# A two-layer graph kernel on eight cores: the stores of layer 1 in 448 rows, the extra head loaded and computed earlier, and a lead of 62 units

## The chip, the cores and the metric

The kernel runs on the 8 cores of one Trainium2 chip, each core with its own program stream on the same code and its own share of the data. The time is that of the slowest core, in microseconds (us) on the device. Each core has TensorE (PE, matrix products; PEld is its weight load), VectorE (DVE), ScalarE (ACT), GpSimd (POOL) and SyncE (SP), which here only issues DMAs; ScalarE issues DMAs too, in order between its own instructions.

## The reference, cut to what matters

```python
# layer 0: h = relu(layernorm(x));  x = x + relu(D^-1/2 (adj + I) D^-1/2 h W)
# layer 1:
h = jnp.maximum(_layernorm(x), 0.0)
q = (h @ Wq.T).reshape(d, n, hd)      # n = 3327 nodes, d = 128 heads, hd = 8
k = (h @ Wk.T).reshape(d, n, hd)      # the reshape cuts the flat rows anew:
v = (h @ Wv.T).reshape(d, n, hd)      # a head is 3327 rows of 8 in the flat order
a = jnp.einsum('dnh,dmh->dnm', q, k) * d ** -0.5
a = jax.nn.softmax(a + adj + adj, axis=2)
out = jnp.einsum('dnm,dmh->dnh', a, v).reshape(n, hd * d)
x = x + out @ Wo.T
```

There are 128 attention heads over 3327 nodes, each with keys and queries of 8 numbers, and the adjacency added twice to the scores. Heads 16 c to 16 c + 15 belong to core c.

## The kernel before, in words

A core keeps 16 heads in two groups of 8 (`GH`), and a first row tile (128 rows) of a 17th head, the *extra head*, since the flat rows of its outputs reach into it.

*Layer 0 and the projection.* `first_sync`, `first_scalar`, `first_vector`, `first_tensor` and `first_gpsimd` (lines 209 to 441) load the core's adjacency rows, build the degrees, multiply, and add to x. Then h2, the layer norm of 4 tiles (`NW`) of 128 rows, is transposed (L428) and multiplied by the weights in 32 products of 384 columns (L441, two instructions each). `zeros(n)` (L391) multiplies a tile of zeros into a spare bank n times: 3 ahead of the layer 0 update (L423), 10 behind it, 3 ahead of the projection. ScalarE rounds q and k to 16 bits (L309), VectorE makes the rest in a second 16-bit plane (L385) and copies v (L387).

*The stores to DRAM.* `store_planes(t)` (L235) writes q and k of tile t as 16 planes each of 256-byte pieces, `store_values(t)` (L240) writes v in rows of 4 KB. There are `KEPT` = 442 rows of 128 entries: three tiles of 128 and a last one of 58. A plane in DRAM has `GP` = `KEPT` x 128 entries. SyncE stores tiles 0 and 1, ScalarE tiles 2 and 3, in this order, with adj0 (1.66 MB, rows 0 to 127 of the adjacency) between the planes and the values. All heads of the first group lie in tiles 0 and 1; the extra head lies in the last tile.

*The maxima.* Softmax needs row maxima. They are swept in `UNITS` = 1352 units: 26 blocks of 256 queries with 52 units each (`XB`). In a unit TensorE multiplies queries by 1024 keys for a head (`maximum`, L665, into X; L663 for the keys' end `mk_end`, every 13th unit from unit 4), and VectorE adds the adjacency and takes the maximum (`sweep`, L637; L634 for the keys' end, which GpSimd reduces in `max_end`). X has two buffers, so TensorE is at most two units ahead. After a block VectorE reduces (L611), GpSimd splits the maxima in planes, VectorE turns them (L617), SyncE stores them (L529) and `load_maxima` loads them into q_blk (L911, L912). For the first block this comes at units 53 to 59.

*The lead.* `LEAD` = 64 units of maxima are run before the attention loop. Among them lies the extra head (`extra_products`, `extra_scores`, `extra_weights`): its scores in 7 chunks at units `XU` = 24 on (TensorE L866, VectorE L828), one exponential on ScalarE (L838) once its bias stands, 26 transposes from unit `XV` = 37 on (L875), copied by ScalarE (L841), and 26 products with v from `XP` = 45 on (L882). Its keys and queries are loaded by ScalarE's queue in `extra_loads` (L809 to L812), its values in `extra_values` (L818). ScalarE's queue also issues the loads of v_pad for the first group (`group_values`, L788) and k_res (`group_keys`, L778 to L782) between its own instructions. `WARM` puts 2 or 3 matmuls of zeros (L1174) behind each unit from unit 50 on.

*The loop.* It has 1352 steps, each `b x 0 y 1`: four products with values (L1163) from step 12 on (`HELD`), a unit of maxima in two halves (x, y), and two fills of scores (0, 1; `scores`, L1143), each followed by an exponential on ScalarE (L1063). Every fourth step ScalarE copies a block of adj_key into S as the scores' bias (L1085). So the last 64 steps have no unit of maxima. SyncE's instructions for step p stand in `tick(p)`, in order: loads of adj_row for the units, adj_key, queries, maxima, and at the change from group 0 to group 1 (about step 650 to 700) eight loads of k_res in one step for each of three pieces, and eight of v_pad in eight steps. After the loop the heads are gathered and multiplied by Wo.

Of the kernel before, what the change touches and what calls it, by code (L numbers as in the profile page):

```python
# [6 lines left out]
P = 128  # L7
# [3 lines left out]
def graph_layers_kernel(nc, n_nodes, n_heads_all, x_own, adj_own, adj, adj_keys, w0, wqkv, wo, ahead_behind, own_next, out):  # L11
# [21 lines left out]
    NW = 4  # L33
# [13 lines left out]
    WB = 2 * QB  # L47
    NBL = NP // QB
    JB = NT // 2
    LEAD = 64  # L50
    ORDER = ("bx0y1",) * 24
    CYCLE = len(ORDER)
    TURN = sum(step.count("x") for step in ORDER)
# [3 lines left out]
    CLOSED, TURNED, STORED, LOADED = 1, 3, 4, 7  # L57
    DEFER = 2

    WARM = {u: 2 if u < 58 else 3 for u in range(50, LEAD)}  # L60

    AK, QR = 5, 8
    PIECES = ((0, 8), (8, 18), (18, 26))

    KR, XR = 60, 40

    KEPT = -(-((HEADS + 1) * N + 1) // P)
    GP = KEPT * P

    HALF_SCALE = float(F) ** -0.5 / 2  # L70
# [39 lines left out]
    def wait(eng, sem, value):  # L110
        eng.wait_ge(sem, value)

    with ExitStack():
# [6 lines left out]
        with ExitStack() as shared:  # L120
# [272 lines left out]
            def first_tensor(pe):  # L393
# [21 lines left out]
                        turn.then_inc(s_ht, 1)  # L415
                last.then_inc(s_ag, 1)
                pe.wait_ge(s_mz, 8)
                zeros(3)
                pe.wait_ge(s_w0, 16)
                pe.wait_ge(s_wb, 2)  # L420
                pe.wait_ge(s_agc, 2)
                for t in range(NW):
                    last = nc.tensor.matmul(small[:, t * F:(t + 1) * F], aggs[:, t * P:(t + 1) * P], w0s[:], start=True, stop=True)  # L423
                last.then_inc(s_u, 1)
                zeros(10)
                for t in range(NW):
                    pe.wait_ge(s_h2, t + 1)
                    last = nc.tensor.transpose(turned[:, t * P:(t + 1) * P], h2[:, t, :], eye[:])  # L428
                last.then_inc(s_h2t, 1)
                zeros(3)  # L430
                pe.wait_ge(s_wc, 2)
                for t in range(NW):
                    for g in range(G):
# [80 lines left out]
            def first_loads(eng, rg, ahead):  # L514

                if ahead:
                    max_keys(eng, 0, 0, [rg])
                    max_queries(eng, 0, 0, 0, [rg])
                else:
                    max_keys_end(eng, 0, [rg])  # L520
                    max_keys(eng, 0, 1, [rg])
                    max_queries(eng, 0, 1, 1, [rg])
                    max_keys(eng, 0, 2, [rg])
# [145 lines left out]
            with ExitStack() as c4:  # L669
# [99 lines left out]

                step_of = {u: p for p in range(-LEAD, CYCLES * CYCLE + AFTER) for u in range(unit_at(p), unit_at(p + 1))}  # L770

                def group_keys(eng, g, piece):

                    r0, r1 = PIECES[piece]
                    cols = slice(r0 * P, r1 * P)
                    for rg in range(2):
                        base = 64 * rg
                        eng.dma_start(k_res[base:base + 16, :, cols], k_pairs[0:16, ds(g * 4, 4), rg, cols]).then_inc(s_kr[piece], 16)  # L778
                        eng.dma_start(k_res[base + 16:base + 32, :, cols], k_pairs[0:16, ds(g * 4, 4), rg, cols]).then_inc(s_kr[piece], 16)
                        n = 3 + rg  # L780
                        eng.dma_start(k_res[base + 32:base + 48, 4 - n:4, cols], k_pairs[0:16, ds(g * 4, n), 1 - rg, cols]).then_inc(s_kr[piece], 16)
                        eng.dma_start(k_res[base + 48:base + 56, 4 - n:4, cols], k_pairs[0:8, ds(g * 4, n), 1 - rg, cols]).then_inc(s_kr[piece], 16)  # L782

                def group_values(eng, g, piece, heads=range(GH)):

# [4 lines left out]

                CHUNKS = [(a, min(WB, NP - a)) for a in range(0, NP, WB)]
                TURNS = [(a, min(4, NT - a)) for a in range(0, NT, 4)]
                XU, XV, XP, QN = 24, 37, 45, LEAD - 18


                BIAS_MOVES = (UNITS - LEAD) // 4 + 6
# [6 lines left out]
                    return S[j % 3][:], adj_key[j % AK][:]  # L803

                def extra_loads(sp):
                    for t in range(NW // 2, NW):
                        wait(sp, s_oqk[t], 32)
                    wait(sp, s_sp, 32)
                    sp.dma_start(qx[0:8, :], q_extra[0:8, 0:P]).then_inc(s_xi, 16)  # L809
                    sp.dma_start(qx[8:24, :], q_extra[0:16, 0:P]).then_inc(s_xi, 16)  # L810
                    sp.dma_start(kx[0:16, :], k_extra[0:16, :]).then_inc(s_xi, 16)
                    sp.dma_start(kx[16:24, :], k_extra[0:8, :]).then_inc(s_xi, 16)  # L812

                def extra_values(sp):
                    for t in range(NW):
                        wait(sp, s_ov[t], 16)
                    wait(sp, s_vx, 1)
                    sp.dma_start(vx[:, :, 0:H], v_heads[:, :, HEADS, :]).then_inc(s_xv, 16)  # L818

# [66 lines left out]
                with nc.Block() as block:  # L886
                    @block.sync
                    def _(sp):
# [46 lines left out]
                        def tick(p):  # L935
# [26 lines left out]
                            for g in (p // (4 * JB * NBL), p // (4 * JB * NBL) + 1):  # L962
                                if g < 1 or g >= NG:
                                    continue
                                for piece, (r0, r1) in enumerate(PIECES):
                                    j = JB * (NBL * g - 1) + r1 // 2 - 1
                                    if p == 4 * j + 15:
                                        fills_done(j)
                                        group_keys(sp, g, piece)
                                    late = p - (AFTER + 2 * rank_of(j, 1) + 3)  # L970
                                    if late == 0:
                                        wait(sp, s_pv, 4 * rank_of(j, 1) + 4)
                                    if 0 <= late < GH:
                                        group_values(sp, g, piece, [late])
# [7 lines left out]
                        for t in range(NW // 2):  # L982
                            wait(sp, s_oqk[t], 32)
                        first_loads(sp, 0, True)
                        first_loads(sp, 0, False)
                        wait(sp, s_t, 1)
                        for t in range(NW // 2):
# [68 lines left out]
                    def _(act):  # L1056
# [6 lines left out]
                            nc.scalar.activation(prob[born(j, d // 4) % QR][:, d % 4, :], S[b][:], ACT.Exp, scale=2.0).then_inc(s_e[b], 1)  # L1063

                        first_scalar(act)
                        for t in range(NW // 2, NW):
                            store_planes(act, t)
                        act.dma_start(adj0[:], adj[0:P, :]).then_inc(s_xi, 16)
                        for t in range(NW // 2, NW):
                            store_values(act, t)  # L1070
                        extra_loads(act)
                        act.wait_ge(s_vz, 3)
                        for t in range(NW // 2):
                            act.wait_ge(s_ov[t], 16)
                        group_values(act, 0, 0)
                        extra_values(act)
                        extra_weights(act)
                        act.wait_ge(s_z, 3)
                        for j in range(3):
# [42 lines left out]
                    def _(pe):  # L1122
# [42 lines left out]
                            done.then_inc(s_pv, count)  # L1165

                        first_tensor(pe)
                        pe.wait_ge(s_vo, G * NW)
                        for u in range(LEAD):
                            maximum(pe, u, 1)  # L1170
                            maximum(pe, u, 0)
                            extra_products(pe, u)
                            for _ in range(WARM.get(u, 0)):
                                nc.tensor.matmul(S[2][:], warm[:, 0:P], warm[:], start=True, stop=True)  # L1174
# [4 lines left out]
                        for c in range(CYCLES):  # L1179
                            fill, unit, due = 2 * CYCLE * c, LEAD + TURN * c, 2 * (CYCLE * c - HELD)  # L1180
                            for letter in "".join(ORDER):
                                if letter in "01":
                                    scores(fill)
                                    fill += 1
                                elif letter in "xy":
                                    maximum(pe, unit, 1 if letter == "x" else 0)
                                    unit += letter == "y"
                                else:
                                    due += quarters(letter)
                                    while end < min(due, 2 * STEPS) and (end == 0 or end % (8 * JB) or fill >= ended + DEFER):  # L1190
                                        n = min(due - end, 2)
                                        part_values(end // 4, end % 4, n)
                                        end += n
                                        if end % (8 * JB) == 0:
                                            ended = fill
# [146 lines left out]
```

## Time and profile before

| | |
|---|---|
| median of 3 runs | 1952.92 us (1952.01 to 1954.22) |
| the profiled execution's own time | 1949.0 us |
| its span (first to last instruction, slowest core) | 1947.2 us |
| spans of the eight cores | 1934.4 to 1947.2 us |
| TensorE busy | 1764.2 us (91% of the span) |
| VectorE busy | 1750.9 us (90%) |
| ScalarE busy | 1645.8 us (85%) |
| GpSimd busy | 1233.7 us (63%) |

A row of the timeline has the start, the duration, the engine (SPq and ACTq are the DMA issues of SyncE and ScalarE), the line of the kernel, the operation, what it writes and reads, and in brackets how long the engine had been idle and what ended that. A row of groups has the count, the busy time, the mean of one in ns, the idle time ahead of them and what ended it. A row of windows has the stretch, its length, the busy time and count of PE, PEld, DVE, ACT and POOL, the granted clock of TensorE as a share of 2.4 GHz, the mean busy share of the 16 DMA engines, and GB/s.

### The profile page before, as it was taken

Reading aid. Unit: us, or ns where it says so; the run is one execution under the profiler, and the core shown is the slowest. Engines: PE = TensorE matmul, PEld = TensorE weight load, DVE = VectorE, ACT = ScalarE, POOL = GpSimd, SP = SyncE. Lnnn points to the kernel's source line nnn. Section 1 sums busy time; section 2 is a strip of 40 time slices with the busy share of each in tenths; the row PEclk is TensorE's granted clock in tenths of the full one; section 3 lists DMA queues with packets and bytes.
Section 4 is the critical chain, followed back from the end, with each engine's and each line's share of the span. In section 5 each row is a group of like instructions: output and inputs, shape, how many; then the busy total and the mean of one; then the engine's idle time right before and its main releaser. Section 6 shows DMA issues by size and latency. Waiting matters only on the chain. (4 is left out here: it accounts for less than half of the span.)

```text
span 1947.2 us, 49722 instructions; the slowest of 8 cores (1934.4 to 1947.2 us)
## 1 busy us (share of the span) xinstructions
PE 1764.2 (91%) x19608; PEld 707.4 (36%) x19608; DVE 1750.9 (90%) x2887; ACT 1645.8 (85%) x3180; POOL 1233.7 (63%) x1859
## 2 busy tenths in 40 slices
PE   3447389999999999999999989999999999999997
PEld 3113023333333433334333433343333333333334
DVE  5877699999999999999999989999999999999913
ACT  3113017999999999999999989999999999999995
POOL 5324646677766777677766766677767777677700
PEclk9557568999999999999999999999999999999999
DMA  9994686443444434444464774443444334333231
GB/s 283 345 341 111 159 129 131 124 120 102 129 126 121 111 113 131 118 120 118 120 133 137 128 163 117 125 123 98 133 125 115 116 115 133 114 119 116 81 98 27
DMA packets 247913, 261.42 MB, mean 134 GB/s; under 512 B 96644, under 2 KB 220157, under 8 KB 244095
## 3 DMA queue, kind: packets, MB, share of 16 engines
q1 hardware_dynamic: 220285, 249.02, 45.7%
q10 hardware_dynamic: 27394, 9.22, 2.8%
q8 instruction: 153, 2.51, 0.5%
q14 instruction: 81, 0.66, 0.1%
HBM read 249.92 MB, written 8.25 MB: 133 GB/s over the span
## 5 line engine op out<-in xcount | busy, mean ns | idle before, releaser
L637 DVE CUSTOM_DVE_ANT_0 swept<-X,adj_row 128x1024 f16<-128x1024 f32 x1248 | 1462.1, 1221 | 38.3 <-PE X L665 31.2
L1063 ACT ACTIVATE prob<-S 128x512 f32<-128x512 f32 x2704 | 1402.8, 594 | 23.3 <-PE S L1143 11.7
L1163 PE MATMUL O<-prob,v_pad 128*32 128x256 f32 x10816 | 865.4, 392 | 19.3 <-ACT o_sb L1094 19.3
L1143 PE MATMUL S<-q_blk,k_res 60*128 60x256 f16 x5408 | 865.5, 274 | 10.2 <-ACT S L1085 5.0
L665 PE MATMUL X<-mk,mq 40*128 40x512 f16 x2496 | 764.1, 392 | 22.8 <-DVE m_part L637 17.7
L596 POOL TENSOR_TENSOR sums<-sums 128x512 f32<-128x512 f32 (+4 forms) x520 | 315.8, 607 | 366.6 <-DVE sums L634 331.9
L665 PEld LDWEIGHTS X<-mk,mq 40*128 40x128 f16 x2496 | 228.6, 94 | 554.2 <-DVE m_part L637 357.4
L598 POOL TENSOR_SCALAR sums<-sums 128x512 f32<-128x512 f32 (+4 forms) x520 | 364.2, 700 | 45.5
L1143 PEld LDWEIGHTS S<-q_blk,k_res 60*128 60x128 f16 x5408 | 308.3, 95 | 132.7 <-ACT prob L1063 98.0
L1163 PEld LDWEIGHTS O<-prob,v_pad 128*32 128x32 f32 x10816 | 213.4, 108 | 309.9 <-issue 282.6
L601 POOL TENSOR_TENSOR sums<-sums 128x512 f32<-128x512 f32 (+3 forms) x416 | 288.9, 694 | 34.8
L1085 ACT ACTIVATE S<-adj_key 128x512 f32<-128x512 f32 x325 | 195.7, 602 | 15.5 <-DMA adj_key<-in_adj_keys 5.3
L634 DVE TENSOR_TENSOR sums<-X,adj_end 128x1024 f32<-128x1024 f32 x104 | 126.4, 1215 | 4.5 <-PE X L663 1.1
L1023 POOL TENSOR_SCALAR q_blk<-q_blk 24x768 f16<-24x768 f16 (+1 forms) x50 | 122.3, 2446 | 7.7 <-DMA q_blk<-q_planes 3.6
L322 DVE TENSOR_REDUCE deg<-row 128x1 f32<-128x3328 f32 x26 | 94.1, 3619 | 28.4 <-DMA row<-in_adj_own 28.3
L407 PE MATMUL agg<-adj_win,hn 128*128 128x512 f32 x52 | 48.3, 1039 | 63.3 <-ACT hn L291 63.3
L637 DVE DVE_READ_ACCUMULATOR2_ANT m_part<- 128x1 f32 x1248 | 103.4, 83 | 0.0
L291 ACT ACTIVATE hn<-xs,h_bias,h_scale 128x128 f32<-128x128 f32 x26 | 12.5, 492 | 95.5 <-POOL h_bias L274 95.5
L663 PE MATMUL X<-mk_end,mq 40*128 40x256 f16 x416 | 63.9, 278 | 3.3 <-DMA mk_end<-k_planes 2.0
L268 POOL TENSOR_SCALAR deg<-deg 128x1 f32<-128x1 f32 x26 | 7.7, 296 | 84.9 <-DVE deg L322 84.8
L838 ACT ACTIVATE scored<-scored,m_bias 128x3328 f32<-128x3328 f32 x1 | 3.1, 3069 | 60.5 <-DVE m_bias L834 60.5
L1112 DVE COPY S<-adj_key 128x512 f32<-128x512 f32 x10 | 6.9, 695 | 49.8 <-ACT prob L1063 49.8
(109 smaller groups left out, 468.8 us busy)
## 6 DMA issues: line engine op xcount, KB each, us to landing
adj_key<-in_adj_keys SPq DMA_DIRECT2D x338, 256.0 KB, 3.9
adj_row<-in_adj SPq DMA_DIRECT2D x156, 512.0 KB, 3.9
row<-in_adj_own SPq DMA_DIRECT2D x26, 1664.0 KB, 11.2
adj_end<-in_adj SPq DMA_DIRECT2D x52, 128.0 KB, 2.1
mq<-q_planes SPq DMA_DIRECT2D x50, 64.0 KB
out_planes<-o_sb SPq DMA_DIRECT2D x192, 9.0 KB
q_blk<-q_planes SPq DMA_DIRECT2D x78, 32.0 KB
k_res<-k_planes SPq DMA_DIRECT2D x15, 128.0 KB
```

Of the source, the lines that this page charges most:

```text
L322: nc.vector.reduce_sum(deg[:, t:t + 1], row[t % RB][:], AX.X).then_inc(s_deg, 1)
L596: nc.gpsimd.tensor_tensor(high, high, low, ALU.subtract).then_inc(s_lx, 1)
L598: nc.gpsimd.tensor_scalar(high, high, 0.0, None, ALU.max).then_inc(s_lx, 1)
L601: nc.gpsimd.tensor_tensor(low, low, high, ALU.add).then_inc(s_lh, 1)
L634: nc.vector.tensor_tensor(sums[i % 2][:], X[u % 2][:].rearrange("p a (b m) -> p (a b) m", m=LC), adj_end[t][:].unsqueeze(1).to_broadcast(( ...
L637: nc.vector.tensor_tensor_reduce(out=swept[u % 2][:], in0=X[u % 2][:], in1=adj_row[gi % 3][:].rearrange("p (a b) -> p a b", a=2), scale=1. ...
L665: done = nc.tensor.matmul(X[u % 2][:, rg, :], mq[x % 3][base:base + XR, d, t * P:(t + 1) * P], mk[c][base:base + XR, d, :], start=True, st ...
L1023: nc.gpsimd.tensor_scalar(rows, rows, -1.0, None, ALU.mult).then_inc(s_qn, 1)
L1063: nc.scalar.activation(prob[born(j, d // 4) % QR][:, d % 4, :], S[b][:], ACT.Exp, scale=2.0).then_inc(s_e[b], 1)
L1085: nc.scalar.activation(*bias_ready(act, j + 3), ACT.Copy).then_inc(s_b[j % 3], 1)
L1143: done = nc.tensor.matmul(S[b][:, t * QB:(t + 1) * QB], k_res[base:base + KR, d // 2, (2 * s + t) * P:(2 * s + t + 1) * P], q_blk[n % 2][b ...
L1163: done = nc.tensor.matmul(O[32 * d:32 * d + 32, 0:QB], v_pad[:, 2 * s + t, 4 * q + d, :], prob[born(j, q) % QR][:, d, t * QB:(t + 1) * QB] ...
```

## The change

- `KEPT` is rounded up to a multiple of 16: 448 rows, so the last tile has 64 rows and a plane 57,344 entries.
- ScalarE stores the planes of tile 3 first, then loads adj0, stores tile 3's values, loads the extra head's q and k (waiting for tile 3 alone), then stores tile 2, then loads the extra head's values (waiting for tile 3 and for GpSimd's memset of vx), and only then the first v_pad.
- The extra head's scores begin at unit 16, transposes at 27, products at 40.
- `LEAD` is 62; the matmuls of zeros behind the units begin at 46, with 3 from 53.
- `zeros` counts are 4, 20 and 7, and in the loop's first 12 steps two matmuls of zeros into O stand ahead of each x.
- SyncE loads both halves of the keys' end, ahead of the other keys that it loads second.
- TensorE's wait for all v copies (`s_vo`) stands ahead of unit 1.
- At the change of groups `group_keys` issues one of its eight parts a step.

```diff
-    LEAD = 64
+    LEAD = 62
-    WARM = {u: 2 if u < 58 else 3 for u in range(50, LEAD)}
+    WARM = {u: 2 if u < 53 else 3 for u in range(46, LEAD)}
-    KEPT = -(-((HEADS + 1) * N + 1) // P)
+    KEPT = -(-((HEADS + 1) * N + 1) // (16 * P)) * 16
-                zeros(3)
+                zeros(4)
...
-                zeros(10)
+                zeros(20)
...
-                zeros(3)
+                zeros(7)
...
                 else:
-                    max_keys_end(eng, 0, [rg])
                     max_keys(eng, 0, 1, [rg])
...
-                def group_keys(eng, g, piece):
+                def group_keys(eng, g, piece, parts=range(8)):
...
-                XU, XV, XP, QN = 24, 37, 45, LEAD - 18
+                XU, XV, XP, QN = 16, 27, 40, LEAD - 18
...
                 def extra_loads(sp):
-                    for t in range(NW // 2, NW):
-                        wait(sp, s_oqk[t], 32)
+                    wait(sp, s_oqk[NW - 1], 32)
...
                 def extra_values(sp):
-                    for t in range(NW):
-                        wait(sp, s_ov[t], 16)
+                    wait(sp, s_ov[NW - 1], 16)
...
-                                    if p == 4 * j + 15:
+                                    part = p - (4 * j + 15)
+                                    if part == 0:
                                         fills_done(j)
-                                        group_keys(sp, g, piece)
+                                    if 0 <= part < 8:
+                                        group_keys(sp, g, piece, [part])
...
                         first_loads(sp, 0, True)
+                        max_keys_end(sp, 0)
                         first_loads(sp, 0, False)
...
                         first_scalar(act)
-                        for t in range(NW // 2, NW):
-                            store_planes(act, t)
+                        last = NW - 1
+                        store_planes(act, last)
                         act.dma_start(adj0[:], adj[0:P, :]).then_inc(s_xi, 16)
-                        for t in range(NW // 2, NW):
-                            store_values(act, t)
+                        store_values(act, last)
                         extra_loads(act)
+                        store_planes(act, last - 1)
+                        store_values(act, last - 1)
+                        extra_values(act)
...
                         group_values(act, 0, 0)
-                        extra_values(act)
                         extra_weights(act)
...
-                        pe.wait_ge(s_vo, G * NW)
                         for u in range(LEAD):
+                            if u == 1:
+                                pe.wait_ge(s_vo, G * NW)
                             maximum(pe, u, 1)
...
                                 elif letter in "xy":
+                                    if letter == "x" and unit - LEAD < HELD:
+                                        pe.wait_ge(s_xoc, 1)
+                                        for _ in range(2):
+                                            nc.tensor.matmul(O[:], warm[:, 0:P], warm[:], start=True, stop=True)
                                     maximum(pe, unit, 1 if letter == "x" else 0)
```

## Rows read from the trace of the kernel before

**Rows 1.** The cores: span and mean granted clock.
```profile
core 7: 1947.2 us, clock 0.943
```
**Rows 2.** Groups of lines, ScalarE, 320 to 1100 us.
```profile
L1063 ACT ACTIVATE prob<-S 128x512 f32<-128x512 f32 x1308 | 678.7, 594 | 6.1 <-PE S L1143 0.4
```
**Rows 3.** The timeline of VectorE, the first two sweeps.
```profile
198.46 1.23 DVE L637 CUSTOM_DVE_ANT_0 swept<-X,adj_row 128x1024 f16<-128x1024 f32 x1 [1.53 <-PE X L665]
...
199.61 1.22 DVE L637 CUSTOM_DVE_ANT_0 swept<-X,adj_row 128x1024 f16<-128x1024 f32 x1
```
**Rows 4.** Groups of lines, VectorE, 198 to 300 us.
```profile
L637 DVE CUSTOM_DVE_ANT_0 swept<-X,adj_row 128x1024 f16<-128x1024 f32 x59 | 69.3, 1220 | 4.4 <-PE X L665 4.3
L634 DVE TENSOR_TENSOR sums<-X,adj_end 128x1024 f32<-128x1024 f32 x5 | 6.1, 1221 | 1.2 <-PE X L663 1.1
...
L828 DVE CUSTOM_DVE_ANT_0 scored<-S,adj 128x512 f32<-128x512 f32 (+1 forms) x7 | 4.5, 649 | 16.1 <-PE S L866 16.1
```
**Rows 5.** The timeline of TensorE, the extra head's first scores.
```profile
243.63 0.60 PE L866 MATMUL S<-kx,qx 24*128 24x512 f16 x1 [16.93 <-DMA kx<-k_planes]
```
**Rows 6.** The timeline of ScalarE's DMA issues, 210 to 252 us.
```profile
210.45 9.44 ACTq L235 DMA_DIRECT2D k_planes<-qk_parts  x1
219.91 7.81 ACTq L1068 DMA_DIRECT2D adj<-in_adj  x1
...
231.66 0.53 ACTq L812 DMA_DIRECT2D kx<-k_planes  x1
232.31 19.20 ACTq L788 DMA_DIRECT2D v_pad<-v_rows  x8
```
**Rows 7.** Windows: first tiles' stores, the last tile's, adj0.
```profile
184.00:188.00 4.00, 3.28 (x11) 1.76 (x10) 3.64 (x12) 3.15 (x9) 1.42 (x1) 1.00 0.97 218
...
216.00:220.00 4.00, 2.25 (x10) 0.37 (x8) 4.00 (x7) 0.00 (x0) 3.12 (x11) 0.50 0.16 37
...
230.00:236.00 6.00, 0.00 (x0) 0.00 (x0) 0.00 (x0) 0.00 (x0) 0.88 (x4) 0.50 0.97 264
```
**Rows 8.** The timeline of GpSimd, the memset of vx.
```profile
220.18 0.29 POOL L1052 MEMSET vx<- 128x234 f32 x1
```
**Rows 9.** Line 788: durations of an issue, min/median/max in ns.
```profile
L788 SPq DMA_DIRECT2D v_pad<-v_rows x35: 411/580/9192, 297.9 to 1154.7; - x35
```
**Rows 10.** The timeline of ScalarE, the extra head's exponential.
```profile
256.77 3.07 ACT L838 ACTIVATE scored<-scored,m_bias 128x3328 f32<-128x3328 f32 x1 [60.50 <-DVE m_bias L834]
```
**Rows 11.** The timeline of TensorE around the zeros, 156 to 169 us.
```profile
156.84 1.49 PE L391 MATMUL pj<-warm 128*128 128x512 f16 x3
...
159.82 2.35 PE L391 MATMUL pj<-warm 128*128 128x512 f16 x10
165.03 1.10 PE L428 MATMUL turned<-ident,h 128*128 128x128 f32 x4 [2.86 <-DVE h L371]
...
168.22 2.26 PE L441 MATMUL pj<-wT,adj_win 128*128 128x384 f32 x3 [1.44 <-DVE adj_win L380]
```
**Rows 12.** Windows: the first projections.
```profile
168.00:172.00 4.00, 3.78 (x6) 2.16 (x7) 3.46 (x10) 3.27 (x8) 3.94 (x2) 0.50 0.00 0
```
**Rows 13.** The timeline of TensorE, the extra head's products.
```profile
271.80 1.02 PE L882 MATMUL O<-weightT,vx 128*9 128x128 f32 x4
```
**Rows 14.** Windows: the loop's first steps.
```profile
300.00:303.00 3.00, 1.52 (x12) 0.41 (x8) 2.72 (x5) 1.65 (x4) 1.10 (x4) 1.00 0.67 47
...
306.00:310.00 4.00, 3.30 (x19) 1.29 (x20) 3.90 (x8) 2.93 (x6) 2.47 (x2) 0.50 1.04 179
310.00:317.00 7.00, 6.71 (x46) 2.51 (x43) 5.73 (x10) 5.49 (x11) 6.17 (x11) 0.51 0.58 136
```
**Rows 15.** The timeline: the maxima's last load, and the first score.
```profile
294.41 0.59 SPq L912 DMA_DIRECT2D q_blk<-maxima  x1
...
299.65 0.27 PE L1143 MATMUL S<-q_blk,k_res 60*128 60x256 f16 x1 [0.78 <-ACT S L1080]
```
**Rows 16.** Waits of ScalarE: us in total, times, longest.
```profile
ACT S L1085 <- DMA adj_key<-in_adj_keys: 5.3, 3, 3.5
```

More of the change, by code:

```diff
@@ L770, in graph_layers_kernel @@
                 step_of = {u: p for p in range(-LEAD, CYCLES * CYCLE + AFTER) for u in range(unit_at(p), unit_at(p + 1))}
-                def group_keys(eng, g, piece):
+                def group_keys(eng, g, piece, parts=range(8)):
                     r0, r1 = PIECES[piece]
                     cols = slice(r0 * P, r1 * P)
[L776 to L782, printed above, removed]
+                    for part in parts:
+                        rg, kind = divmod(part, 4)
+                        base, n = 64 * rg, 3 + rg
+                        own, others = (k_pairs[0:16, ds(g * 4, m), x, cols] for m, x in ((4, rg), (n, 1 - rg)))
+                        if kind < 2:
+                            rows = slice(base + 16 * kind, base + 16 * kind + 16)
+                            eng.dma_start(k_res[rows, :, cols], own).then_inc(s_kr[piece], 16)
+                        elif kind == 2:
+                            eng.dma_start(k_res[base + 32:base + 48, 4 - n:4, cols], others).then_inc(s_kr[piece], 16)
+                        else:
+                            eng.dma_start(k_res[base + 48:base + 56, 4 - n:4, cols], k_pairs[0:8, ds(g * 4, n), 1 - rg, cols]).then_inc(s_kr[piece], 16)
                 def group_values(eng, g, piece, heads=range(GH)):
```

## The prediction

> **What bounds the kernel now.** I read the cores first, then the groups of lines in the attention loop, then the lead (the 64 units of maxima ahead of it) by groups, timeline and windows. The slowest core is core 7 [rows 1]; all times below are its own. In the loop ScalarE sets the tempo: between 320 and 1100 us its 1308 exponentials (654 steps) have 6.1 us of idle time ahead of them in 780 us [rows 2]. A step is 780 / 654 = 1.19 us there, and all 1352 steps have to be run whatever is done ahead of them. So the loop's length hardly moves with this change, and what can be won is the time at which it begins, about 300 us. In the lead VectorE sets the tempo, with 1.15 us a unit when nothing stops it (the first sweep starts at 198.46, the second at 199.61 [rows 3]), and the reader is to see what stops it: 16.1 us in one piece before the extra head's scores, 4.4 us in small pieces behind X, and 1.1 us at the keys' end [rows 4]. The 16.1 us are TensorE waiting for the extra head's keys kx until 243.63 [rows 5]. The loads were issued only at 231.66, since ScalarE's queue had been stuck in issues, among them 9.44 us for the k planes of the last tile and 7.81 us for adj0 [rows 6]. The windows tell why [rows 7]: full tiles of 128 rows are stored with the DMA engines 97% busy at 218 GB/s, but while the last tile of 58 rows is stored, 16% of them are busy and 37 GB/s move, which is two or three engines out of 16.
>
> **The change part by part** (us; minus is a gain).
>
> *448 rows and the last tile first.* The last tile's planes are 58 x 16 x 256 B x 2 = 0.48 MB, at 37 GB/s 12.8 us; with 64 rows they are 0.52 MB, at 218 GB/s 2.4 us. No row shows a store of 64 rows; the nearest is the full tile of 128, twice as many, so I take its rate, and the other end is 37 GB/s again. The Trainium skill (DMA: Bandwidth & Descriptors, "Why a DMA increments its semaphore by 16 and not by 1") says that a DMA uses the largest number of engines up to 16 that divides its outer dimension: 2 for 58, 16 for 64. The first agrees with the 16% of the trace; by the second the 2.4 us hold, by the same 37 GB/s the stall below would be some 14. Ahead of kx in ScalarE's queue there now lie 0.52 MB of planes, 1.70 MB of adj0 and 0.26 MB of values, and not the third tile's 1.5 MB; beside them SyncE's queue stores 1.05 MB of values and loads 0.5 MB of adj_row. From about 199 (the first issue of planes) that is 4.0 MB and some 0.35 MB of first loads left over, at the 264 GB/s of adj0 [rows 7] 16.5 us: kx lands at 216 to 217. VectorE can use it when unit 16 is swept, at 198.46 + 17 x 1.15 = 218.0, and needs about 1 us from landing to scores. So the stall falls from 16.05 to between 0 and 4, I take 1: **-15.0**. With the narrow rate again it would be about 14.
>
> *What is late next.* On ScalarE the third tile's stores, then vx, then eight loads of v_pad now stand ahead of the exponential of the scores. vx waits for its memset on GpSimd, done at 220.47 [rows 8]; everything behind it on ScalarE waits too: v_pad, the exponential, and through it the transposes of unit 27. The eight issues took 19.20 us [rows 6] with the narrow value store ahead of them in the queue; the same DMA on SyncE's queue has a median of 0.58 us [rows 9], so 4.6. ScalarE is then free between 225.6 and 240.2. The scores and their bias are complete at 218.0 + 1 + 12.4 (from 243.63 to 256.77, less 0.75 for the first scores; [rows 5, 10]) = 231.4, and the transposes have 3.4 us until unit 27 against an exponential of 3.07 [rows 10]. The price is 0 to 9; as the narrow store is gone I go near the low end: **+1.5**.
>
> *Keys' end loaded by SyncE.* Both halves of mk_end are issued ahead of the other keys on SyncE, and ScalarE issues two fewer. The 1.1 us that VectorE waits for it at unit 4 [rows 4] end: **-1.1**; at worst it stays (0). The wait for s_vo moved behind unit 0 I cost at nothing (0 to -0.6): unit 0 also needs queries that land at about the same time.
>
> *Zeros in the projection.* A zero matmul takes 0.43 us at the granted clock of 1.2 GHz (three in 1.49) and 0.215 at 2.4 (ten in 2.35) [rows 11]. The fourth in front of the update stands on the path: +0.4. The ten more need 2.2 us of 2.86 idle, the four more 0.9 of 1.44 [rows 11], so the layer norm on VectorE hides them; without that cover they cost 3. They are there at the place where the clock falls: 0.50 from 168 to 172 [rows 12]. At 2.4 GHz the first projections (0.64 apart) come 0.32 apart, five pairs of them ahead of VectorE's own 0.53 to 0.64 per pair; I get 1.7 earlier for the last of 16 pairs. The planes' stores and the loads behind them follow as far as the DMA engines do. Between +0.4 and -1.7, I take **-1.2**.
>
> *Two units fewer in the lead.* 2 x 1.15 = **-2.3**. The sweeps come back inside the loop, under ScalarE's 1.19 a step. Without that cover 0.
>
> *Extra head earlier, more warm matmuls.* Transposes (units 27 to 39) and products (40 to 52) no longer overlap. Products take 1.02 for a pair at 1.2 GHz [rows 13], with X about 1.5 a unit: 6 x 0.35 = 2.1 lost, then seven units at 1.40 with two zeros: 1.8. Together 3.9 against 4.4 before [rows 4]. From -2 to +3, I take **0**.
>
> *Zeros in the loop's first 12 steps.* The clock there is 1.00 until 303, then 0.50 until 317 [rows 14], and when the value products come ScalarE is busy 5.49 of 7.00 us. TensorE is busy 1.52 of 3.00 at 2.4 GHz, 0.58 a unit; two zeros make it 1.01, inside 1.15. If they hold the clock, 1.0 to 1.5 of ScalarE's idle goes: **-1.0**. If the clock falls all the same, 3.30 of 4.00 busy is 0.94 a unit, with 0.86 of zeros 1.80: 12 x 0.65 = +8.
>
> *Maxima's way.* The last load of maxima is issued at 294.41 and the first score is at 299.65 [rows 15]. The issue takes 0.59 and landing some 2 us, so 2.6 are spare; two units fewer take 2.3, faster units 56 and 57 another 0.5: **+0.3** (0 to +1.5). TensorE waits there in order, with unit 62's second half and VectorE behind it.
>
> *k_res one part a step.* ScalarE waits 5.3 us three times in all for adj_key [rows 16], at the change of heads. The eight issues in a row delay one adj_key by up to 3.5, but all of them are ahead of the next but one, and SyncE issues without a pause there: **-0.5** (0 to -4).
>
> Fewer semaphore waits on ScalarE's queue and the same computation remain; nothing for them. Sum: -15.0 + 1.5 - 1.1 - 1.2 - 2.3 + 0 - 1.0 + 0.3 - 0.5 = -19.3. The profiled execution took 1949.0 (span 1947.2 and 1.8 around it) and would take 1929.7. The median of the runs is 3.9 above it, so 1952.9 - 19.3 = **1933.6**.
>
> **Rivals.**
> 1. *The stall moves.* The exponential waits behind v_pad (+5 beyond my term), or the clock falls under the zeros of the loop (+8), or both. For it: ScalarE's order of issues [rows 6], the fall at 303 [rows 14]. Against it: the queue empties faster without the narrow store. 1938 to 1948.
> 2. *The change does not do what it says.* 64 rows still go to few engines; the stall stays at about 14: 1933.6 + 13 = 1946.6. Against it: 128 rows go to all engines.
> 3. *Slower: the planes' pitch.* With 448 rows a plane is 448 x 128 x 2 = 114,688 B long, a multiple of 16 KB; before it was 113,152 B. Stores and loads that walk across 16 planes then keep their low address bits. If they lose half their rate, the two first tiles (2.1 MB, 9.6 us at 218 GB/s), the first keys and queries (7 us from 190.5 to unit 0) and the last tile cost 9.6 + 7 + 2.4 = +19 and the gain is gone; below half the kernel is slower, at 0.4 of the rate +28.5: 1962. For it: these stores run at the full rate of the engines and have no room [rows 7]. The Trainium skill (DMA: Bandwidth & Descriptors, "Latency and other measured facts") has a slower HBM at large power-of-two row pitches, yet from 2 MiB on, and still 207 GB/s at 512 KiB; by that rule this pitch is harmless, and no trace here shows the new one.
>
> **How the numbers follow.** Forecast 0.72, own range 1925 to 1940; rival 1 0.16; rival 2 0.05; rival 3 0.07. About 0.2% (4 us) is what a measurement tells from no change: faster than 1949 takes the forecast, rival 1, and most of rival 2: 0.90; same 0.04 (what rivals 1 to 3 leave near 1953), slower 0.06. The low end is the likeliest's with all terms at their better ends but one or two (1924); above, up to rival 1's 1944.
>
> **What would show it.** The wait for kx under 4 us [it was 16.93, rows 5] and no window of 16% before it: the main step is right. A wait of 10 us or more: rival 2. ScalarE's exponential of the extra head starting more than 2 us after its bias: rival 1, as would be a clock of 0.5 in the loop's first 12 steps. DMA at under 150 GB/s in the first tiles' stores: rival 3. The forecast is wrong if the loop itself (first exponential to last) changes by more than 4 us, or if it starts later than 285.

## The result: 0.96% slower, and the profile after

The changed kernel took 1973.28 us (median of 10 runs, 1967.85 to 1985.57); the kernel before, run beside it, 1953.74. The ratio is 1.0096 (95% interval 1.0073 to 1.0119): about 19 us slower, where 19 us faster had been forecast. The profiled execution took 1971.47 us. Its slowest core is core 3, from which all rows of after come unless another kernel is named; before is core 7, as in the rows ahead of the prediction. A ratio is to the kernel before as it ran beside that experiment, over the executions in which no die showed a lower granted clock, so it is not the median divided by 1953.74.

```profile
core 3: 1969.7 us, clock 0.942
```

The first table to read is one by stages. It is worked out from the traces: the length of each stage in us on each of the eight cores, then the mean over the cores. "Projection" is the start of the first product to the end of the last; "to kx" the first sweep to the extra head's first scores on VectorE; "to loop" from there to the first exponential of the loop; "first 40" the next 40 exponentials; "rest" from there to the end of the last one. The kernels below "after" are the experiments.

| kernel | projection | to kx | to loop | first 40 | rest of loop | ratio to before (95%) |
|---|---|---|---|---|---|---|
| before | 27.7 | 43.8 | 56.9 | 29.2 | 1590.6 | |
| after | 26.0 | 23.8 | 64.0 | 27.1 | 1625.3 | 1.0096 (1.0073-1.0119) |
| e1: after, lead 64 | 26.1 | 22.3 | 65.0 | 27.0 | 1590.0 | 0.9914 (0.9895-0.9933) |
| e2: before, lead 62 | 28.0 | 43.3 | 55.5 | 29.2 | 1628.8 | 1.0195 (1.0170-1.0220) |
| e3: after, loads two units earlier | 26.0 | 23.4 | 64.6 | 27.0 | 1628.1 | 1.0130 (1.0106-1.0154) |
| e4: after, lead 63 | 26.1 | 22.2 | 64.0 | 27.0 | 1597.4 | 0.9937 (0.9917-0.9956) |
| e5: before, 448 rows | 27.7 | 30.5 | 57.8 | 29.5 | 1590.9 | 0.9931 (0.9912-0.9950) |
| e6: after, way one unit earlier | 26.1 | 22.4 | 64.2 | 27.0 | 1607.5 | 1.0006 (0.9995-1.0017) |
| e7: e1, 442 rows | 26.1 | 38.7 | 64.7 | 27.0 | 1589.8 | 1.0002 (0.9989-1.0016) |
| e9: e1, extra head at unit 20 | 26.1 | 24.1 | 63.6 | 27.0 | 1591.2 | 0.9907 (0.9887-0.9926) |
| e10: e1, no zeros in the loop | 26.1 | 22.2 | 65.7 | 29.6 | 1591.0 | 0.9947 (0.9927-0.9966) |
| e11: e1, old zeros in the projection | 27.6 | 23.2 | 64.6 | 27.0 | 1591.9 | 0.9947 (0.9927-0.9966) |
| e12: e1, k_res eight at once | 26.1 | 23.2 | 65.1 | 27.0 | 1588.2 | 0.9909 (0.9880-0.9938) |

Ahead of the loop the kernel came out faster, though by less than forecast: from the first sweep to the first exponential it takes 87.9 us and not 100.7, so -12.8, where the terms of the prediction for this stretch make -16.6. (The column "to loop" is longer by 7.1 only because the extra head now comes eight units earlier and leaves more of the lead behind it.) The loss is all in one column, the rest of the loop: +34.7 us (1625.3 - 1590.6), in the stage that the prediction had set aside with "hardly moves". The groups of lines of ScalarE from 320 to 1100 us say the same (columns: count | busy, mean ns | idle ahead and what ended it): against [rows 2] it runs 43 exponentials fewer in the same 780 us, with 26.9 us of idle time ahead of them and not 6.1, and TensorE's scores end 20.9 of these.

```profile
L1067 ACT ACTIVATE prob<-S 128x512 f32<-128x512 f32 x1265 | 659.4, 594 | 26.9 <-PE S L1148 20.9
L1090 ACT ACTIVATE S<-adj_key 128x512 f32<-128x512 f32 x159 | 95.7, 602 | 5.1
```

So TensorE is late with S. Its waits over the whole span (us in total, times, longest) have a line that stands in the same list of before with 0.6 us, once:

```profile
PE S L1148 <- issue: 26.5, 24, 2.7
...
PE S L867 <- DMA kx<-k_planes: 5.7, 1, 5.7
```

Twenty-four times, and the loop has 25 changes from one block of 256 queries to the next. "Issue" means that the profile shows no instruction that released it; at these places the matmul is the first that reads the new maxima in q_blk. The timeline of such a place, first before, where this matmul does not wait: the turn on VectorE, the four stores, the four loads, and the block's first score (its second half, L912, stands once).

```profile
726.37 0.24 DVE L617 STREAM_TRANSPOSE m_tr<-m_pln 128x64 f16<-128x64 f16 x1
```

```profile
726.64 1.75 SPq L529 DMA_DIRECT2D maxima<-m_tr  x4
...
729.46 0.61 SPq L911 DMA_DIRECT2D q_blk<-maxima  x1
...
731.30 0.59 SPq L912 DMA_DIRECT2D q_blk<-maxima  x1
```

```profile
734.92 0.38 PE L1143 MATMUL S<-q_blk,k_res 60*128 60x256 f16 x2
```

From the turn to the end of the last issue it is 731.89 - 726.37 = 5.52 us; the score comes 8.55 us after the turn, without idle time. The same block in after, in the same order:

```profile
724.68 0.24 DVE L616 STREAM_TRANSPOSE m_tr<-m_pln 128x64 f16<-128x64 f16 x1
...
734.91 1.23 DVE L636 CUSTOM_DVE_ANT_0 swept<-X,adj_row 128x1024 f16<-128x1024 f32 x1 [3.16 <-PE X L664]
...
736.89 1.23 DVE L636 CUSTOM_DVE_ANT_0 swept<-X,adj_row 128x1024 f16<-128x1024 f32 x1 [0.74 <-PE X L664]
```

```profile
724.96 1.95 SPq L528 DMA_DIRECT2D maxima<-m_tr  x4
...
729.95 0.61 SPq L912 DMA_DIRECT2D q_blk<-maxima  x1
...
731.79 0.59 SPq L913 DMA_DIRECT2D q_blk<-maxima  x1
```

```profile
730.79 0.39 PE L664 MATMUL X<-mk,mq 40*128 40x512 f16 x1
733.87 0.62 PE L1148 MATMUL S<-q_blk,k_res 60*128 60x256 f16 x4 [2.69 <-issue]
```

```profile
734.49 1.08 ACT L1067 ACTIVATE prob<-S 128x512 f32<-128x512 f32 x2 [2.76 <-PE S L1148]
736.48 1.08 ACT L1067 ACTIVATE prob<-S 128x512 f32<-128x512 f32 x2 [0.90 <-PE S L1148]
738.46 1.08 ACT L1067 ACTIVATE prob<-S 128x512 f32<-128x512 f32 x2 [0.90 <-PE S L1148]
```

The reader is to see three things. The way from the turn to the score takes 733.87 - 724.68 = 9.19 us here, and over the 25 blocks 6.9 to 9.2. TensorE works in order, so with the score it holds the other half of the unit (X), and VectorE waits 3.16 us behind it. And ScalarE does not lose 2.76 us once: it loses 0.90 on each of the next two steps. The windows give the reason (last four columns of each line: POOL's busy time, granted clock, DMA share, GB/s):

```profile
725.00:730.00 5.00, 5.00 (x64) 2.12 (x62) 5.00 (x8) 4.94 (x10) 3.65 (x3) 1.00 0.28 60
730.00:733.00 3.00, 1.18 (x14) 0.25 (x10) 1.76 (x4) 1.69 (x4) 2.69 (x4) 1.00 0.02 7
733.00:737.00 4.00, 3.13 (x23) 1.14 (x27) 1.34 (x3) 1.61 (x4) 3.22 (x9) 0.51 0.82 242
737.00:741.00 4.00, 4.00 (x38) 1.20 (x32) 2.91 (x5) 3.00 (x7) 0.00 (x0) 0.64 0.33 71
741.00:745.00 4.00, 4.00 (x54) 1.77 (x58) 4.00 (x7) 3.89 (x8) 0.00 (x0) 1.00 0.24 70
```

TensorE was busy 1.18 of 3 us, and then its granted clock was 0.51 and 0.64 (1.2 GHz for most of it) until 741. The wait of 2.69 us cost ScalarE 2.76 + 0.90 + 0.90 = 4.6 us in this block; over 25 blocks the 34.7 us are 1.4 each.

Not every wait is followed by a lower clock. Three blocks later the wait is 0.45 us (the score comes at 924.46), and the window behind it is at full clock:

```profile
924.00:928.00 4.00, 3.56 (x45) 1.52 (x46) 3.51 (x7) 3.63 (x8) 3.41 (x8) 1.00 0.88 259
```

From one turn on VectorE to the next a block takes 62.08 us in before. In after, nine of the 25 waits on core 3 (1.29 to 2.69 us) have a lower clock in the 4 us behind them, 0.50 to 0.68, and the block is 1.3 to 2.7 us longer than the wait explains (the change of groups left out); behind the others (up to 1.21 us) the clock is 1.00, and the block is longer by the wait and some 0.1. The length of a wait alone does not decide: in e2 one of 2.40 us had 1.00 behind it. Between core 3 of after and core 3 of before the rest of the loop differs by 39.6 us (1629.7 - 1590.1): some 26.5 are the waits, some 13 the low clock behind nine of them.

### The profile page after: what moved, and what is told of

It reads as the page before. It is cut to its first block and busy times, and to the rows that moved or that the text cites. A ratio compares the mean times of both kernels' runs of the same rounds, so it can differ in the third digit from the quotient of the medians.

```text
span 1969.7 us, 49813 instructions; the slowest of 8 cores (1953.9 to 1969.7 us)
## 1 busy us (share of the span) xinstructions
PE 1783.7 (91%) x19654; PEld 709.9 (36%) x19654; DVE 1748.6 (89%) x2887; ACT 1650.3 (84%) x3180; POOL 1233.6 (63%) x1859
## 5 line engine op out<-in xcount | busy, mean ns | idle before, releaser
L1148 PE MATMUL S<-q_blk,k_res 60*128 60x256 f16 x5408 | 858.8, 274 | 31.7 <-issue 26.5
L1148 PEld LDWEIGHTS S<-q_blk,k_res 60*128 60x128 f16 x5408 | 304.1, 95 | 151.7 <-ACT prob L1067 89.5
L600 POOL TENSOR_TENSOR sums<-sums 128x512 f32<-128x512 f32 (+3 forms) x416 | 288.7, 694 | 34.7
L268 POOL TENSOR_SCALAR deg<-deg 128x1 f32<-128x1 f32 x26 | 7.7, 296 | 87.7 <-DVE deg L322 87.6
```

Source lines behind the costliest of these rows:

```text
L600: nc.gpsimd.tensor_tensor(low, low, high, ALU.add).then_inc(s_lh, 1)
L1148: done = nc.tensor.matmul(S[b][:, t * QB:(t + 1) * QB], k_res[base:base + KR, d // 2, (2 * s + t) * P:(2 * s + t + 1) * P], q_blk[n % 2][b ...
```

## The experiments

Theory A: with a lead of 62 the maxima of *every* block come two steps later relative to that block's scores than with 64, and the way turn, stores, loads no longer fits. Rival theories for the longer loop: B, the new pitch of the planes (448 rows) slows the loads in the loop; C, one k_res load a step or the zeros in the loop disturb it; D, the time is lost ahead of the loop after all.

**e1 and e2: the lead alone, undone and done.**

```diff
# e1, from after
-    LEAD = 62
+    LEAD = 64
# e2, from before
-    LEAD = 64
+    LEAD = 62
```

> The changed kernel with a lead of 64 units again, all else of the change kept. Theory A (the maxima's way: with two units fewer ahead, the maxima of a block of 256 queries are loaded two steps later against the block's first scores, and TensorE waits for them at nearly all of the 26 block starts, about 1.4 us each with what follows): the loop from first to last exponential comes back from 1652 to about 1619 us (mean over the cores), the lead gets 2.3 longer, the time is about 1940. Theory B (the new pitch of the planes slows the loads of queries and keys in the loop): the loop stays at 1650, the time at 1973 or some 2 above. Theory C (the zeros in the loop's first steps, or the k_res parts one a step): the loop stays long too.

> The kernel before with a lead of 62 units and nothing else. Theory A: the loop grows by about 33 us, from 1620 to some 1653, the lead is 2.3 shorter, the time about 1984. Theories B and C: nothing but the shorter lead, about 1951.

Measured: e1 1931.64 us, ratio 0.9914, rest of the loop 1590.0, as in before. e2 1986.06 us, ratio 1.0195, rest of the loop 1628.8. The waits of TensorE in e2 (core 3) have the same line again, with nothing else of the change in the kernel; in e1's list it is gone.

```profile
PE S L1143 <- issue: 33.2, 24, 9.6
```

Theory A holds and B, C and D fall as causes of the loss: the lead makes it alone, and without it the rest of the change makes the kernel faster than both.

The longest wait of e2, 9.6 us, is its change from group 0 to group 1. There SyncE has the eight loads of k_res, in one step, ahead of the loads of the maxima:

```profile
1121.54 2.42 SPq L529 DMA_DIRECT2D maxima<-m_tr  x4
...
1124.07 0.36 SPq L778 DMA_DIRECT2D k_res<-k_planes  x1
...
1127.27 0.46 SPq L782 DMA_DIRECT2D k_res<-k_planes  x1
...
1128.35 0.60 SPq L911 DMA_DIRECT2D q_blk<-maxima  x1
```

On core 3 of after only two of the eight stand ahead of them, and this wait is 1.9 to 3.1 us over the eight cores, where it is 9.5 to 10.6 in e2. With a lead of 62, k_res one part a step is thus likely worth some 7 us; that part was not undone alone with this lead.

**e3: the loads two units earlier in SyncE's order.** If a busy SyncE issued the loads late, this would mend it.

```diff
-    CLOSED, TURNED, STORED, LOADED = 1, 3, 4, 7
+    CLOSED, TURNED, STORED, LOADED = 1, 3, 4, 5
```

> The changed kernel (lead 62) with the load of a block's maxima at unit 5 of the next block and not at unit 7, that is two steps earlier, as far ahead of the block's first scores as it was before the change. Theory A: the waits at the block starts go, the loop is 1620 to 1625, the time about 1938; it would be less of a gain if SyncE, which then waits for the store of the maxima nearly at once, holds other loads up by 1 to 2 us a block. Theories B and C: 1973 as before.

Measured 1975.42 us, ratio 1.0130, TensorE's wait 23.8 us in 24 times: no help, and the expectation of a gain missed. SyncE's waits (core 3) show why: the loads now stand earlier in the queue and wait there for the landing of the stores, 28.8 us in all where it was 17.4 in after. In after too, in 25 of the 26 blocks of core 3, the first load is issued within 0.02 us of the landing of the last store. Not the place in the queue but the chain of turn, stores and landing binds.

```profile
SPq L912 <- DMA maxima<-m_tr: 28.8, 26, 2.9
```

**e6: the whole way one unit earlier.** Turn, store and load each move up by one.

```diff
-    CLOSED, TURNED, STORED, LOADED = 1, 3, 4, 7
+    CLOSED, TURNED, STORED, LOADED = 1, 2, 3, 6
```

> The changed kernel (lead 62) with the whole way of the maxima one unit earlier: turned behind unit 2 of the next block and not 3, stored at 3, loaded at 6. Theory A, put more narrowly after the last runs (what is late is the chain turn, store, landing, load, landing, which takes 9 us and begins with VectorE's turn; the unit at which the load stands changes nothing, since it waits for the store's landing): a unit won at the head of the chain is worth what a unit of lead is, the loop falls from 1652 to about 1626 as with a lead of 63, the time is 1935 to 1940. If the load's place or something else of the lead counted, the loop would stay at 1650.

Measured 1948.91 us, ratio 1.0006; the expected 1935 to 1940 missed by about 10. TensorE's wait for the maxima fell from 26.5 to 6.4 us, as with a lead of 63, but the rest of the loop is still 17.5 us above e1, and 10.1 above e4, which has a like wait of TensorE. The waits of VectorE (core 3) name the new one: the turn waits for GpSimd's planes of the maxima in every block, some 0.3 us each. A block in which TensorE does not wait for the maxima takes 62.3 us here from turn to turn, and 62.08 in e4 and before; one in which it waits is longer by the wait and 0.37, not 0.08. So on core 3 the new wait accounts for some 6 of the 7.0 us by which its rest of the loop (1607.3) is above that of e4 there (1600.3). This is read from the traces; the wait was not taken away alone.

```profile
DVE m_tr L616 <- POOL m_pln L575: 9.5, 26, 1.5
```

**e4: a lead of 63.**

```diff
-    LEAD = 62
+    LEAD = 63
```

> The changed kernel with a lead of 63 units. Theory A: one step (1.19 us) more between the load of the maxima and the scores leaves about 0.2 to 0.4 us of the wait at a block start, the loop is 1622 to 1632, the time 1941 to 1952, between those with 62 and 64 and much nearer to 64. Theories B and C: 1974.

Measured 1937.94 us, ratio 0.9937, TensorE's wait 7.1 us in 10 times. The price of a unit of lead is not even: the rest of the loop goes 1590.0, 1597.4, 1625.3 for 64, 63 and 62. It follows from the margin. With 64 the score comes 8.55 us after the turn; with 63 the shortest distance is 7.3; with 62 it would be some 6.5 without the waits (9.19 - 2.69 in the block shown). The way takes 6.9 to 9.2 in after, so 63 fits most blocks and 62 none.

**e5 and e7: the 448 rows alone, done and undone.**

```diff
# e5, from before
-    KEPT = -(-((HEADS + 1) * N + 1) // P)
+    KEPT = -(-((HEADS + 1) * N + 1) // (16 * P)) * 16
# e7, from e1
-    KEPT = -(-((HEADS + 1) * N + 1) // (16 * P)) * 16
+    KEPT = -(-((HEADS + 1) * N + 1) // P)
```

> The kernel before with 448 rows in DRAM and nothing else: the old order of stores, the extra head from unit 24, lead 64. Theory D (the narrow store of 58 rows alone made the stall): ScalarE's queue then moves some 6 MB ahead of kx together with SyncE's at about 250 GB/s, kx lands near 222, and unit 24 needs it at 226: the stall falls from 13 to 16 us to 0 to 2, the time is about 1936. Theory E (the order and the earlier unit were needed too): a stall of 6 us or more is left, the time is 1942 or more.

> The changed kernel with lead 64 and with 442 rows again. Theory D: the last tile's planes and values go at 37 GB/s again, some 13 and 6 us, kx lands 10 to 14 us later than with 448 rows, VectorE's stall at unit 16 is 10 to 16 us and the time 1931.6 + 8 to 12, about 1941. Theory E: the order alone brings most of it, 1931 to 1935. Theory B, the pitch: the loop is shorter than 1617 by 2 us or more.

Measured: e5 1933.98 us, ratio 0.9931; e7 1947.95 us, ratio 1.0002. The extra head's first scores on TensorE (core 3), in e7 and then in e1:

```profile
232.10 0.60 PE L867 MATMUL S<-kx,qx 24*128 24x512 f16 x1 [19.26 <-DMA kx<-k_planes]
```

```profile
213.33 0.60 PE L867 MATMUL S<-kx,qx 24*128 24x512 f16 x1 [3.31 <-DMA kx<-k_planes]
```

The narrow last tile made most of the stall, and the six more rows end it, with the order of the stores and the unit of the extra head as they were (e5: 30.5 us to kx, of which 25 units of 1.15 are 28.75). The pitch of 114,688 B did no harm: the rest of the loop is 1590.0 with it and 1589.8 without, and the first tiles' stores move 212 GB/s in after (184 to 188 us) against 218 [rows 7], far from the 150 that the prediction had set as the sign of rival 3. The Trainium skill (DMA: Bandwidth & Descriptors, "Why a DMA increments its semaphore by 16 and not by 1") has the number of engines as the largest divisor up to 16 of the outer dimension; 58 against 64 rows agrees with it: the DMA engines are busy 16% in [rows 7], and from 196 to 228 us in after, with 64 rows, no window of 4 us is under 83%.

**e9: the extra head at unit 20.** Four units more for kx to land, from e1.

```diff
-                XU, XV, XP, QN = 16, 27, 40, LEAD - 18
+                XU, XV, XP, QN = 20, 31, 44, LEAD - 18
```

> The changed kernel with lead 64 and the extra head from unit 20 (transposes from 31, products from 44). The stall for kx at unit 16, 3 to 5 us in the traces, should be hidden behind four more units: 1931.6 less 2 to 4, about 1929. If the work of the extra head is late instead, since only 20 units are left behind the start of the products, no gain or up to 2 us more.

Measured 1930.71 us, ratio 0.9907, no gain over e1 that can be told. The table shows 24.1 us to kx, and 21 units of 1.15 are 24.15: the wait is gone; but the two stages to the loop together are 87.7, against 87.3 in e1. Most of it came back in small pieces: VectorE's wait for kx went from 2.8 to 0.1 us (mean over the cores), its waits of the sweeps behind X from 3.6 to 5.6. The expected gain missed.

**e10, e11, e12: the small parts, each undone in e1.**

```diff
# e10
-                                    if letter == "x" and unit - LEAD < HELD:
-                                        pe.wait_ge(s_xoc, 1)
-                                        for _ in range(2):
-                                            nc.tensor.matmul(O[:], warm[:, 0:P], warm[:], start=True, stop=True)
# e11
-                zeros(4)
+                zeros(3)
...
-                zeros(20)
+                zeros(10)
...
-                zeros(7)
+                zeros(3)
# e12
-                                    if 0 <= part < 8:
-                                        group_keys(sp, g, piece, [part])
+                                        group_keys(sp, g, piece)
```

> The kernel of e1 (after with LEAD = 64) without the two zero matmuls ahead of x in the loop's first 12 steps. If the zeros hold the clock there, as the prediction took them to, the first 40 steps take 29 us again and not 27.0, and the time goes from 1931.6 to about 1934. If they only fill idle time of TensorE, the first 40 steps stay at 27 and the time at 1931 to 1932.

> The kernel of e1 with the old counts of zeros ahead of and in the projection (3, 10, 3 instead of 4, 20, 7). If they hold the clock, the projection takes 27.8 us again and not 26.1 and everything behind it comes as much later: 1933.3. If the difference between the kernels had another cause, the projection stays at 26.1 and the time at 1931.6.

> The kernel of e1 with the eight loads of k_res in one step, as before. By the prediction's term the one part a step is worth 0.5 us (0 to 4): 1932 to 1936. If the adj_key loads behind them had room anyway, ScalarE's idle time between 1085 and 1180 us stays at 6 to 7 us and the time at 1931 to 1932.

Measured: ratios 0.9947, 0.9947 and 0.9909, against 0.9914 for e1. The first 40 exponentials take 29.6 us without the zeros in the loop and 27.0 with them; the projection 27.6 with the old counts and 26.1 with the new. The windows of the loop's first steps in e10 (core 7), where the clock falls to 0.50 as in [rows 14]:

```profile
291.00:295.00 4.00, 2.99 (x20) 1.28 (x20) 4.00 (x9) 2.19 (x4) 0.00 (x0) 0.68 0.86 155
295.00:302.00 7.00, 6.19 (x41) 2.48 (x38) 6.90 (x12) 5.85 (x12) 5.79 (x6) 0.50 1.06 154
```

In e11 the granted clock is 0.50 from 166 to 170 us, where it is 1.00 in after. The zeros hold the clock at both places. Their ratios differ from e1's by 0.33%, some 6 us, where the stages account for 2.6 and 1.5; the intervals overlap, and the rest is not explained by a stage. With a lead of 64, k_res is worth nothing either way: e12 equals e1, and ScalarE's waits for adj_key at the change of groups are no longer with the eight at once (0 to 4.4 us over the eight cores in e12, 2.1 to 5.0 in e1).

## Why the prediction was wrong, by its own steps

*Two units fewer, and the maxima's way: the step that failed.* The prediction saw the right mechanism, priced it at +0.3 (0 to +1.5) and counted it once, for the first block. That single price was good: in after the first block's score waits 0.23 us.

```profile
288.45 0.38 PE L1148 MATMUL S<-q_blk,k_res 60*128 60x256 f16 x2 [0.23 <-DMA q_blk<-maxima]
```

But the lead sets the distance between a unit's sweep and its use for the whole loop, since step p always runs unit p + `LEAD`. The same way with the same lost margin comes at 25 later blocks, where each step is 1.19 us, so two steps are 2.4 us, and where the stores land later in some blocks: on core 3 of after the first load is issued 3.1 us after the turn in the first block and 3.1 to 5.3 in the others. The trace of before had most of what was needed: 5.52 us from the turn to the last issue's end, plus some 2 of landing as the prediction took it, is 7.5, against 8.55 until the score. (The landing was 1.49 us in after, 733.87 less the end of the last issue.) Some 1.0 to 1.5 us were spare, not 2.4, and in blocks whose stores land late less (one block of before already waits 0.55). The other half of the error is the sentence that the sweeps "come back inside the loop, under ScalarE's 1.19 a step": the sweeps did, the way of their results did not. Measured: +34.7 us in the rest of the loop where +0.3 stood, with the low clock behind the longer waits as a part of it that the prediction had not asked about. The section on what would show it held the test (a loop changed by more than 4 us; from the first exponential to the last it is 32.6 longer; and its start, 289.0 on core 3 and 285.3 as a mean, is later than 285), but no rival had this mechanism, so the range ended at 1944.

*The kx stall: right in cause, mis-sized.* Forecast 16.05 to 1, -15.0. VectorE's groups of lines from 198 to 290 us in after, against [rows 4]:

```profile
L636 DVE CUSTOM_DVE_ANT_0 swept<-X,adj_row 128x1024 f16<-128x1024 f32 x58 | 68.3, 1221 | 7.1 <-PE X L664 7.0
L633 DVE TENSOR_TENSOR sums<-X,adj_end 128x1024 f32<-128x1024 f32 x5 | 6.1, 1215 | 0.4 <-PE X L662 0.3
...
L829 DVE CUSTOM_DVE_ANT_0 scored<-S,adj 128x512 f32<-128x512 f32 (+1 forms) x7 | 4.5, 648 | 4.8 <-PE S L867 4.8
```

4.8 us are left (e1, same core: 2.4), so from one slowest core to the other the term was -11 to -14. The slowest core of before also had more of this wait than the others: as a mean over the eight cores it goes from 14.0 to 4.3 us, and to 2.8 in e1, -9.7 and -11.2. The bytes ahead of kx were counted, and its landing expected at 216 to 217; it was issued from 212.63 on, with other queues' transfers beside it, and the first scores could be read at 223.5. The credit went to three edits together: e5 gives most of it to the rows alone.

*ScalarE late, +1.5: about right by luck, for a wrong reason.* The timeline of ScalarE's issues and the exponential:

```profile
212.63 0.49 ACTq L813 DMA_DIRECT2D kx<-k_planes  x1
...
214.09 7.83 ACTq L235 DMA_DIRECT2D k_planes<-qk_parts  x1
...
226.00 11.81 ACTq L791 DMA_DIRECT2D v_pad<-v_rows  x8
237.86 3.07 ACT L839 ACTIVATE scored<-scored,m_bias 128x3328 f32<-128x3328 f32 x1 [40.51 <-issue]
```

The v_pad issues took 11.81 us, not 4.6: the narrow store was not what made them slow [rows 6]. The bias stood at 235.87, so the exponential was 1.99 late and VectorE waited 1.82 us at 242.27, behind the transposes that read it. That is just under the 2 us that the prediction had set as the sign of rival 1: its place was real, and the later kx, which put the bias 4.5 us later than the 231.4 expected, had left it room.

*Keys' end, -1.1: right in kind.* Its wait of 1.1 [rows 4] is 0.3, so -0.8.

*Zeros in the projection, -1.2: right*, -1.5 by e11. The clock, 0.50 in [rows 12], is 1.00 from 166 to 182 us in after. *Zeros in the loop, -1.0: right in sign, too small*; e10 gives -2.6. The first steps' window in after, against [rows 14]:

```profile
298.00:305.00 7.00, 7.00 (x70) 2.71 (x72) 7.00 (x12) 6.84 (x14) 6.12 (x6) 1.00 1.05 186
```

*Extra head and warm matmuls, 0:* from the first sweep to the loop e1 takes 87.3 us and before 100.7, so -13.4 where the stall's, ScalarE's and keys' end terms and this one make -14.6; within 1.2 there is no sign against it. *k_res, -0.5:* nothing with a lead of 64 (e12). *Rival 2 and rival 3:* refuted by e5 and e7.

With the lead left at 64 the same sum would have been -19.3 + 2.3 - 0.3 = -17.3; e1 measured 0.9914 of 1952.92, -16.8 (interval -13.1 to -20.5). That it comes so near is in part luck: the stall was priced some 1 to 4 too high, and the zeros in the loop 1.6 too low. The kernel to keep is e1.

## What to carry to other kernels

A distance in a software pipeline (a lead, a depth, an offset in steps) is spent again at every turn of the loop: look up the longest way of a result between its stages (compute, store, landing, load, landing), take its margin at several turns, and multiply what is lost by their number. A unit that returns "under cover" returns with everything that depends on it. And where the last tile of a store has a leftover number of rows (58 here), try the rounded number (64) alone first: here it carried some four fifths of the gain (0.69% in e5, 0.86% in e1).

## What the runs showed of the hardware that was not expected

- After a wait of 2.69 us on TensorE in a full loop the granted clock went from 1.00 to 0.51 in the next window and 0.64 in the one after; ScalarE paid 4.6 us for it. After a wait of 0.45 us it stayed at 1.00.
- The small round trip of the maxima to DRAM and back, four stores and four loads, took 6.9 to 9.2 us from the turn to the first use; in one block the stores took 1.07 us from the last issue's end to the first load, in another kernel's same block 3.04.
- Eight v_pad loads took 11.81 us to issue on ScalarE with no narrow store ahead of them; on SyncE later in the run the median was 0.58 each [rows 9].
